# A graph attention layer: two slabs' masks in one transposed word, and negative sums apart for two of four row blocks

**Profile.** One profiled execution on the slowest core, in us unless ns is written; L12 is line 12 of the kernel. 1 busy time (PEld: TensorE's weight loads), 2 busy tenths in 40 slices (PEclk: granted clock), 3 DMA queues, 4 the chain that ended last, 5 costly groups with the idle time before them and its releaser, 6 DMA issues.

```text
span 1053.5 us, 32124 instructions
## 1 busy us (share of the span) xinstructions
PE 1020.2 (97%) x13192; PEld 961.9 (91%) x13192; DVE 818.5 (78%) x2196; ACT 894.1 (85%) x1044; POOL 191.6 (18%) x209
## 2 busy tenths in 40 slices
PE   7798899999999999999999999999999999999995
PEld 7797799999999999999999999999999999999995
DVE  3799978877877878776878787777787877787875
ACT  4798999888989888998988989898988899898851
POOL 0054012120212112021211212021121202121121
PEclk9999999999999999999999999999999999999998
DMA  8786799999999999999999999999999999999920
GB/s 261 256 291 207 252 332 345 269 333 292 324 277 322 287 320 305 330 279 297 305 311 308 322 294 301 309 320 284 314 303 288 329 301 314 302 294 302 325 46 12
DMA packets 226371, 301.84 MB, mean 287 GB/s; under 512 B 70256, under 2 KB 95024, under 8 KB 226096
## 3 DMA queue, kind: packets, MB, share of 16 engines
q10 hardware_dynamic: 153872, 272.47, 86.2%
q1 hardware_dynamic: 72352, 27.31, 11.5%
HBM read 280.82 MB, written 4.23 MB: 271 GB/s over the span
## 4 chain that ended last, share of the span: by engine, by line
PE 87%; DVE 4%; issue 3%; ACT 3%; DMA 2%; POOL 1%; ACTq 0%; SPq 0%; POOLq 0%; DVEq 0%
PE acc L1057 43%; PE acc L1054 40%; PE psT L1044 3%; DMA x_sign<-in_x_dram 1%; ACT x_sign L510 1%; DVE x_sign L725 1%; DVE values L686 1%; ACT mask L469 1%; PE acc L998 1%; PE psT L988 1%; DVE scratch L746 0%; POOL values L361 0%; DVE scratch L738 0%; ACTq L296 0%; ACT values L502 0%
## 5 line engine op out<-in xcount | busy, mean ns | idle before, releaser
L1057 PE MATMUL acc<-values,shared 128*128 128x129 f16 x7680 | 890.2, 222 | 0.0
L1054 PE MATMUL acc<-values,shared 128*128 128x258 f16 x3840 | 888.5, 273 | 0.0
L1057 PEld LDWEIGHTS acc<-values,shared 128*128 128x128 fp8e4 x7680 | 749.4, 98 | 50.8
L469 ACT ACTIVATE mask<-slabs 128x2048 uint8<-128x2048 int32 x256 | 488.6, 1910 | 83.7 <-DVE shared L719 67.4
L1054 PEld LDWEIGHTS acc<-values,shared 128*128 128x128 fp8e4 x3840 | 377.6, 98 | 0.0
L510 ACT ACTIVATE x_sign<-s_row,steep_t 128x512 uint8<-128x512 f32 x512 | 338.8, 711 | 9.4 <-DVE shared L738 4.4
L725 DVE TENSOR_SCALAR x_sign<-s_row,neg_t 128x512 uint8<-128x512 f32 x512 | 286.8, 602 | 0.0
L738 DVE SCALAR_TENSOR_TENSOR shared<-psT,x_sign 128x256 int32<-128x256 int32 x256 | 96.8, 420 | 167.3 <-PE psT L1044 166.2
L719 DVE SCALAR_TENSOR_TENSOR shared<-mask 128x256 int32<-128x256 int32 x236 | 100.1, 425 | 0.0
L746 DVE SCALAR_TENSOR_TENSOR shared<-psT,shared 128x256 int32<-128x256 int32 x256 | 95.7, 415 | 0.0
L396 POOL TENSOR_TENSOR scratch<-mean_wh,empty 128x512 f32<-128x512 f32 x15 | 15.6, 1042 | 427.6 <-DVE rden L768 427.6
(11 more groups left out here) (107 smaller groups left out, 516.1 us busy)
## 6 DMA issues: line engine op xcount, KB each, us to landing
slabs<-in_adj_dram ACTq DMA_DIRECT2D x504, 512.0 KB, 8.8
x_sign<-in_x_dram SPq DMA_DIRECT2D x16, 256.0 KB, 4.9
slabs<-in_adj_dram SPq DMA_DIRECT2D x8, 512.0 KB, 6.1
scratch<-in_x_dram ACTq DMA_DIRECT2D x16, 256.0 KB, 6.3
s_row<-s_line SPq DMA_DIRECT2D x1, 3840.0 KB, 12.8
out_dram<-scratch ACTq DMA_DIRECT2D x15, 256.0 KB, 10.1
shared<-shared SPq DMA_TRANSPOSE x112, 8.9
out_dram<-scratch SPq DMA_DIRECT2D x4, 64.0 KB, 1.8
```

What stands on the lines that cost most here:

```text
L469: nc.scalar.activation(mask[n % MB], slab[n % RING], ACT.Sign).then_inc(mask_ready, 1)
L1054: mm(acc[r][:, 0:2 * C1], pos[:, at:at + P], values_of[:, 0:2, :], start=start, stop=False, skip_group_check=True)
L1057: ins = mm(acc[r][:, 2 * C1:3 * C1], neg[:, at:at + P], values_of[:, k, :], start=False, stop=stop and k == 3, skip_group_check=True)
```

**Old kernel.**

| | before |
|---|---|
| median of 3 (lowest to highest) | 1054.42 us (1053.8 to 1055.98) |
| the profiled execution's own time | 1055.31 us |
| its span | 1053.5 us |
| TensorE products busy | 1020.2 us (97%), 13192 instructions |
| TensorE weight loads busy | 961.9 us (91%) |
| VectorE busy | 818.5 us (78%) |
| ScalarE busy | 894.1 us (85%) |
| GpSimd busy | 191.6 us (18%) |
| granted TensorE clock, mean | 0.989 |
| DMA, mean over the span | 287 GB/s |
| share of the queue with the transposing DMAs | 11.5% |

**Computes.**

```python
Wh = x @ W
e = (Wh @ a1)[:, None] + (Wh @ a2)[None, :]
e = jnp.where(e > 0, e, 0.2 * e)
e = jnp.where(adj > 0, e, -9e15)        # adj: 8192 x 8192 int32, 0 or 1
h_prime = jax.nn.softmax(e, axis=1) @ Wh
out = layernorm(x + jax.nn.elu(h_prime), axis=-1)
```

**Modification.** A packed word now holds the masks of two slabs (a pair, counted by `e`): the even slab's in bits 0 and 1 of each byte, the odd slab's in bits 2 and 3. One transposition serves both. As a byte with a higher bit is four times as large when read as fp8, the values of the odd slabs are scaled by a quarter more. Pairs go to the transposing DMA from pair 16 (slab 32) on, every second one. TensorE has two banks for turned words instead of three; the two that are left take, from group 2 on, the negative sums of row blocks 0 and 1, high and low part in one 258-wide product instead of two 129-wide ones. VectorE adds the two halves when it mixes. TensorE turns pair `e` ahead of slab `2e - 1` up to pair 10, and later ahead of slab `2e - 4` (not before slab 20). The first and the last slab of a group run over all four chunks of a row block before the next one.

```diff
-    TB = 3
+    TB = 2
+    LATE_PAIRS = 10
+    PAIR_LEAD = 4
+    FIRST_SPLIT = 2
+    SPLIT_BLOCKS = 2
-    SIDE_BITS = (0x01010101, 0x02020202)
+    SIDE_BITS = ((0x01010101, 0x02020202), (0x04040404, 0x08080808))
+    ODD_SCALE = 0.25
-    PACK_LEAD = 4
-    NORM_LEAD = 6
-    FIRST_DMA = 32
-    FIRST_LONG = 20
+    PACK_LEAD = 5
+    NORM_LEAD = 7
+    FIRST_DMA = 16
+    FIRST_LONG = 10
...
+        def turned_last(e):
+            return max(d for d in range(e) if not by_dma(d) and pe_turns(d) == pe_turns(e) - TB)
+
+        def pairs_ahead_of(p):
+            return [e for e in range(1, NG * SLABS // 2)
+                    if not by_dma(e) and (2 * e - 1 if e <= LATE_PAIRS else max(2 * LATE_PAIRS, 2 * e - PAIR_LEAD)) == p]
+
+        def split_block(g, r):
+            return g >= FIRST_SPLIT and r < SPLIT_BLOCKS
...
+        neg_acc = [psT[TB + r][:, :] for r in range(SPLIT_BLOCKS)]
...
             def pack(n):
...
+                e = n // 2
+                pair = packed[pack_slot(e)]
+                low, high = mask_ints[n % MB][:, 0, :], mask_ints[n % MB][:, 1, :]
                 dve.wait_ge(mask_ready, n + 1)
...
+                if n % 2 == 0:
+                    if pack_slot_used_by(e) >= 0:
+                        wait_turned(dve, pack_slot_used_by(e))
+                    nc.vector.scalar_tensor_tensor(pair, high, 1, low, ALU.logical_shift_left,
+                                                   ALU.bitwise_or).then_inc(pack_ready, 1)
+                else:
+                    dve.wait_ge(pack_ready, n)
+                    nc.vector.scalar_tensor_tensor(pair, low, 2, pair, ALU.logical_shift_left,
+                                                   ALU.bitwise_or).then_inc(join_step, 1)
+                    dve.wait_ge(join_step, e + 1)
+                    nc.vector.scalar_tensor_tensor(pair, high, 3, pair, ALU.logical_shift_left,
+                                                   ALU.bitwise_or).then_inc(pack_ready, 1)
...
             def combine(g, blocks=range(RB)):
...
+                    upper = nc.vector.scalar_tensor_tensor(mix[:, r, :], acc[r][:, 0:C1], alpha[:, i:i + 1],
+                                                           neg_part[:, r, :], ALU.mult, ALU.add)
+                    if split_block(g, r):
+                        upper.then_inc(mix_half, 1)
+                        dve.wait_ge(mix_half, (g - FIRST_SPLIT) * SPLIT_BLOCKS + r + 1)
+                        nc.vector.scalar_tensor_tensor(mix[:, r, :], neg_acc[r][:, 0:C1], beta[:, i:i + 1],
+                                                       mix[:, r, :], ALU.mult, ALU.add).then_inc(mix_ready, 1)
+                    else:
+                        upper.then_inc(mix_ready, 1)
...
+            def transposes(e):
+
+                pe.wait_ge(pack_ready, 2 * e + 2)
+                if e >= TB:
+                    pe.wait_ge(neg_ready, 2 * turned_last(e) + 2)
+                for c in range(SC):
+                    ins = nc.tensor.transpose(turned[(pe_turns(e) - 1) % TB][:, c, :],
+                                              packed[pack_slot(e)].bitcast(F16)[:, c * P:(c + 1) * P], ident_h[:, :])
+                ins.then_inc(psT_ready, 1)
+
+            def one_block(g, m, pos, neg, c, r, start, stop):
...
+                apart = split_block(g, r)
+                ins = mm(acc[r][:, 0:2 * C1], pos[:, at:at + P], values_of[:, 0:2, :],
+                         start=start, stop=stop and apart, skip_group_check=True)
+                if apart:
+                    return mm(neg_acc[r][:, 0:2 * C1], neg[:, at:at + P], values_of[:, 2:4, :],
+                              start=start, stop=stop, skip_group_check=True)
                 for k in (2, 3):
                     ins = mm(acc[r][:, 2 * C1:3 * C1], neg[:, at:at + P], values_of[:, k, :],
                              start=False, stop=stop and k == 3, skip_group_check=True)
...
+            def step(p):
+
+                g, m = p // SLABS, p % SLABS
+                if p + AHEAD < SLABS and EARLY_SUMS + p * SC < NC:
+                    sum_values(range(EARLY_SUMS + p * SC, EARLY_SUMS + (p + 1) * SC))
+                for e in pairs_ahead_of(p):
+                    transposes(e)
+                if p < SLABS:
+                    pe.wait_ge(low_parts, p + 1)
+                pe.wait_ge(neg_ready, p + 1)
+                products(g, m, RB * g - RB + 1 if g and m == 0 else None)
```

More of the change, by code:

```diff
@@ L127, in gat_kernel @@
         stat = sb("stat", [P, 16], F32)
-        T_MAX, WH_MAX, T_MIN_NEG, T_NEG, T_NEG_LEAK, WH_INV, TO_TOP, TO_MEAN, RANGE, NARROW_F = (
-            slice(k, k + 1) for k in range(3, 13))
+        T_MAX, WH_MAX, T_MIN_NEG, T_NEG, T_NEG_LEAK, WH_INV, TO_TOP, TO_MEAN, RANGE, NARROW_F, TO_TOP_ODD = (
+            slice(k, k + 1) for k in range(3, 14))
         gmax = sb("gmax", [P, NG], F32)
@@ L171, in gat_kernel @@
         swung = [m.bitcast(F16).rearrange("p (c w) -> p c w", c=SC) for m in swung_words]
[L173 to L180, removed]
-        def turned_mask(n):
-            if by_dma(n):
-                return swung_words[dma_turns(n)[0]].rearrange("p (c w) -> p c w", c=SC)
-            return turned_words[(pe_turns(n) - 1) % TB]
@@ L187, in wait_turned, with by_dma, pe_turns, dma_turns @@
-        def wait_turned(eng, n):
-            if by_dma(n):
-                slot, uses = dma_turns(n)
+        def by_dma(e):
+            return e >= FIRST_DMA and e % 2 == 1
+        def pe_turns(e):
+            return e + 1 if e < FIRST_DMA else FIRST_DMA + (e - FIRST_DMA) // 2 + 1
+        def dma_turns(e):
+            k = (e - FIRST_DMA) // 2
+            return k % DB, k // DB + 1
+        def turned_mask(n):
+            e = n // 2
+            if by_dma(e):
+                return swung_words[dma_turns(e)[0]].rearrange("p (c w) -> p c w", c=SC)
+            return turned_words[(pe_turns(e) - 1) % TB]
@@ L190, in wait_turned @@
+        def wait_turned(eng, e):
+            if by_dma(e):
+                slot, uses = dma_turns(e)
                 eng.wait_ge(swung_landed[slot], 16 * uses)
             else:
[L192 to L200, removed]
+                eng.wait_ge(psT_ready, pe_turns(e))
@@ new lines, in pack_slot, with pack_slot_used_by @@
+        def pack_slot(e):
+            return e % KB if e < FIRST_LONG else KB + (e - FIRST_LONG) % KL
+        def pack_slot_used_by(e):
+            if e < FIRST_LONG:
+                return e - KB
+            return e - KL if e >= FIRST_LONG + KL else -1
+        def turned_last(e):
[3 more added lines that the diff above has]
+                    if not by_dma(e) and (2 * e - 1 if e <= LATE_PAIRS else max(2 * LATE_PAIRS, 2 * e - PAIR_LEAD)) == p]
@@ L250, in gat_kernel @@
         pack_ready = sem("pack_ready")
+        join_step = sem("join_step")
         pos_ready = sem("pos_ready")
@@ L265, in gat_kernel @@
         mix_ready = sem("mix_ready")
+        mix_half = sem("mix_half")
         total_ready = sem("total_ready")
@@ L317, in _ @@
                 sp.wait_ge(wt_ready, 3)
-                for n in range(FIRST_DMA, NG * SLABS):
-                    if by_dma(n):
-                        slot, uses = dma_turns(n)
+                for e in range(FIRST_DMA, NG * SLABS // 2):
+                    if by_dma(e):
+                        slot, uses = dma_turns(e)
                         if uses > 1:
-                            sp.wait_ge(neg_ready, n - 2 * DB + 1)
-                        sp.wait_ge(pack_ready, n + 1)
-                        sp.dma_start_transpose(swung[slot], packed[pack_slot(n)].bitcast(F16)).then_inc(swung_landed[slot], 16)
+                            sp.wait_ge(neg_ready, 2 * (e - 2 * DB) + 2)
+                        sp.wait_ge(pack_ready, 2 * e + 2)
+                        sp.dma_start_transpose(swung[slot], packed[pack_slot(e)].bitcast(F16)).then_inc(swung_landed[slot], 16)
             with sp.Else():
@@ L365, in _ @@
             with pool.If(path_of(pool) == 1):
-                pool.wait_ge(qs_ready, 2)
+                pool.wait_ge(qs_ready, 4)
                 for m in WIDE_Q:
@@ L491, in high_values @@
                 if m == 0:
-                    act.wait_ge(qs_ready, 2)
+                    act.wait_ge(qs_ready, 4)
                 if m - 2 in WIDE_Q:
@@ L527, in evacuate @@
                         act.wait_ge(slab_used, SLABS * g + SLABS)
-                    for part, k, factor in ((neg_part, 2, beta), (rest_part, 1, alpha)):
-                        nc.scalar.activation(part[:, r, :], acc[r][:, k * C1:(k + 1) * C1], ACT.Copy,
-                                             scale=factor[:, bass.ds(g * RB + r, 1)]).then_inc(part_ready, 1)
+                    i = g * RB + r
+                    below = neg_acc[r][:, C1:2 * C1] if split_block(g, r) else acc[r][:, 2 * C1:3 * C1]
+                    nc.scalar.activation(neg_part[:, r, :], below, ACT.Copy, scale=beta[:, i:i + 1]).then_inc(part_ready, 1)
```

(60 more changed lines are left out.)

**After the run.** Change in run time: -1.7%.

The changed kernel takes 1037.03 us (median of 4, 1035.26 to 1038.32) against 1054.2 us (median of 4, 1053.8 to 1055.98): a ratio of 0.9833, 95% interval 0.9812 to 0.9853, or 17.2 us less. The two profiled executions differ by 20.1 us in span, 1053.5 against 1033.4.

The account below looks back on a forecast made before the run. The prediction took TensorE to set the pace from 150 to 1000 us. Savings of 12 us on transposes and 19 us on wide products, less 7 us given back, made 24 us: 1030 us, range 1021 to 1043.

Parts of the forecast that it names:

- The main cause: From 150 to 1000 us TensorE sets the pace, busy 200 us in 200; the change takes 31 us off it.
- Transposes, 208 x 0.057 = 12 us: On TensorE, transposes fall from 496 to 288; 208 fewer at 0.057 us each save 12 us.
- The wide product, 1792 x 0.0105 = 19 us: On TensorE in 14 groups, 1792 blocks get one wide product for two narrow ones, saving 19 us.
- Three us for 12 slabs of group zero with a longer pack: VectorE is full from 60 to 110 us; some 12 slabs with 0.21 us more cost 3 us.
- Three us idle at slab 20, for pair 12: TensorE turns pairs 11 and 12 together; pair 12's pack comes behind VectorE's split of slab 22: about 3 us idle once.
- one more normalization: In the ramp, one more normalization on a full ScalarE costs 1.9 us.
- One join of 0.42 us a pair on VectorE: VectorE gets one join of 0.42 us every second slab; with mixing, about 0.25 us a slab on 2.95.
- Transfers have room: Crossbar turns halve, and 331 GB/s was moved in one stretch against the 288 GB/s the slabs would need.
- The way to the other side: VectorE's and ScalarE's mutual waits bind at group borders, each slab takes 3.85 us: about 1070 us; slower got 0.06.
- its three losses, 3 + 3 + 1.9: Given back in the ramp: 3 us in group zero, about 3 us idle at slab 20, 1.9 us for a normalization.

**Why the prediction was right in its direction, and 7 us off its likeliest time.**

The forecast was 1030 us, in a range of 1021 to 1043; measured were 1037.03 us.

The main cause holds: TensorE set the pace through the middle of the kernel before, and the change took work off it. Two of its parts were undone one at a time. With the negative sums of all blocks back in narrow products the kernel took 1049.63 us, 12.6 more than the changed one; with 224 transposes put back on TensorE, and nothing else, it took 1049.6 us, 12.6 more too. These 224 are the transposes that the change removed from slab 32 on. Together 25.2 us, the gain before what was given back, if the two add up; no run undid both at once. The trace agrees: a slab from 500 to 700 us takes 0.116 us less than before the change, 26.0 us over 224 slabs, and groups 2 to 14 are 1.83 us shorter each.

Point by point:

- **Transposes, 208 x 0.057 = 12 us.** The price was right: 0.056 us each was measured (the forecast's own figures, 3.775 - 16 x 0.229 for two, give 0.0555). The count was not. It was read from one group of the page, 496, and the 80 of the first 20 slabs stand in another; 576 fell to 288. From slab 32 on, where TensorE is full, 224 went and gave 12.6 us. The other 64 lie in the first 32 slabs, where TensorE waits anyway for part of the time; what they gave was not measured. That 12 came so near 12.6 is luck: the count that was too small lay close to the 224 that matter. A rise in VectorE's packing work did not eat it, since VectorE's 90% in the middle left TensorE full.
- **The wide product, 1792 x 0.0105 = 19 us.** The mechanism was right, the size was not: this is the largest miss, 12.6 us measured, about 6 less. The forecast cut one block at the start of its first narrow product and read 0.109 for the wide and 0.120 for two narrow ones out of times rounded to 0.01 us. A difference of a few nanoseconds can't be read that way. The timeline after shows a whole cycle, here four blocks of the changed kernel, two split and two not:

```profile
600.02 0.27 PE L1104 MATMUL acc<-values,shared 128*128 128x258 f16 x1
600.14 0.27 PE L1107 MATMUL psT<-values,shared 128*128 128x258 f16 x1
...
603.63 0.27 PE L1104 MATMUL acc<-values,shared 128*128 128x258 f16 x1
```

Sixteen blocks start in 603.63 - 600.02 = 3.61 us, a mean of 0.2256. With 0.229 for an unsplit block a split one takes 0.222: 0.007 us saved, and 1792 x 0.007 = 12.5 us. So a wide product takes 0.111 us and two narrow ones 0.118. The Trainium skill (TensorE: Matmul & The Clock Gate, section "Wait — 56ns, not 53.3ns?") gives back-to-back products their columns at 2.4 GHz plus a fixed 2.5 ns or so each, by which the merge would save 2.5 ns a block, an estimate of 4.5 us in all. The trace disagrees in size, with about 7 ns a block for products that each load weights of their own, and it decides; it agrees that there is a cost per product that fewer products avoid.

- **Three us for 12 slabs of group zero with a longer pack.** Too large: ScalarE began mixing the first group at 131.39 us against 131.30, and in six more kernels with the same group 0 at 131.43 to 133.38, so 0.1 to 2.1 us. VectorE was full there as forecast (19.93 of 20 us from 90 to 110 us). From 110 to 130 us ScalarE is full in both kernels (20.00 of 20 us) and may be what sets when the group's sums are taken; no run tried it.
- **Three us idle at slab 20, for pair 12.** Right in place and reason, too small. There were two waits, since pair 11 also had to wait for its pack, 5.6 us in all, and behind them the 1.2 GHz clock for about 6 us, which cost 2.2 more. With pairs 11 to 15 turned later and nothing else changed the kernel took 1031.49 us, 5.5 us less. The 1.9 us for one more normalization was not measured by itself.
- **One join of 0.42 us a pair on VectorE.** Too cheap: packing took 178.8 us in place of 100.1, 0.67 us more a pair, as 42 of one step's 118 operations took 1.15 us in place of 0.42, those looked at while GpSimd was running. The conclusion held: VectorE needs 179.50 / 200 x 3.659 = 3.28 us of a slab, against the 3.2 forecast, and ScalarE 3.30 against 3.43, and TensorE still leads.
- **Transfers have room.** Only half right. In the changed kernel ScalarE waits 1.4 us for slabs. But with 56 crossbar turns added in the rhythm of the kernel before, it waits 38.9 us and the kernel takes 1040.93 us. TensorE was full beside 112 turns in the kernel before, so halving them gave little by itself; it kept the shorter slab from losing about 4 us of what TensorE had gained.
- **The way to the other side,** ScalarE and VectorE at 90% binding each other at the group borders, did not come: TensorE has no wait at all between 200 us and the end of its products that the record shows.

In sum the forecast had 31 - 7 = 24 us, although its three losses, 3 + 3 + 1.9, make 7.9. The runs give 25.2 - 5.5 = 19.7 us from the three parts that were tried, against 17.2 between the medians and 20.1 between the two profiled spans. The 2.5 us between the first two numbers stay open. The longer group 0, with its 0.1 to 2.1 us, is one candidate; the two banks in place of three and the other order of chunks in a group's first and last slab were not tried alone. Single times of the changed kernel lie 3 us apart.

The time fell within the range, and yet the chances were set too boldly. Measured was 1.7% less, and with 2% as the line between faster and same, that is same, which the forecast gave 0.02, though its range up to 1043 us reached well across that line at 1033 us.

**What to carry to other kernels.**

Where one engine is full, count its instructions and take the count from all groups of it and not from the costliest one, and price each kind by how many a long full stretch holds, not by the distance of two rounded starts. A change of lead or batching should be walked through the one place where the schedule changes step: for each wait there, ask in which iteration of the other engine its signal comes. And after TensorE has been made faster, look again at what had just enough room at the old pace, here the loads beside the crossbar turns.

**What the runs showed of the hardware.**

- A 129-wide product with its own weight load takes 0.059 us in a full stream and a 258-wide one 0.111 us: joining two saves about 7 ns, 6% of the pair. A transpose of 128 columns in such a stream takes 0.056 us.
- Two idle stretches of 2.75 and 2.85 us, with four transposes between them, were followed by some 6 us at 1.2 GHz, which cost 2.2 us beside the 5.6 us idle. In the kernel before, one wait of 3.85 us was followed by a mean clock of 0.83 from 130 to 140 us. At the same place seven kernels with the new group 0 waited 2.68 to 2.70 us: four kept 1.00 behind it and three fell to 0.50, so the same wait can go either way.
- The place of a crossbar turn in the queue mattered more here than its traffic. The same 112 turns cost 3.9 us when they were two slabs apart and 43 us when they stood in pairs, with ScalarE waiting 38.9 and 74.6 us for slabs.
- In the group from 200 to 260 us, the three operations of VectorE's last packing step that started while GpSimd was at work took 1.15 us, the others 0.42; the same pattern came back in the groups behind it.
